# Graph layer: edge product split around its wait for attributes, and row numbers of the additions kept in a table

## The edit

TensorE waits for the turned attributes only behind the first block's 24 feature matmuls, in every group. In group 0 VectorE copies the attributes of group 1 out of PSUM in the third of four mish blocks instead of after the fourth. The row numbers of the additions go into a table with columns for all 40 tiles (in the place of `dst_pad`), so VectorE no longer waits for earlier additions before it writes them; GpSimd waits for these instead, copies the four columns of the group to `add_now`, and issues the additions from there.

```diff
+    add_row = place("add_row", [P, ET], I32, at_pad)
...
-    add_row = place("add_row", [P, GT], I32)
+    add_now = place("add_now", [P, GT], I32)
...
+            def stage_rows(g):
+
+                if past(16 * GT * g):
+                    pool.wait_ge(added, 16 * GT * g)
+                pool.wait_ge(add_row_ready, g + 1)
+                pool.tensor_copy(add_now, add_row[:, bass.ds(g * GT, GT)]).then_inc(add_staged, 1)
+
             def add_rows(g, j):
-                chosen, summed, before = to_count(g + 1), to_count(GT * g + j + 1), to_count(16 * (GT * g + j))
+                if j == 0:
+                    stage_rows(g)
+                staged, summed, before = to_count(g + 1), to_count(GT * g + j + 1), to_count(16 * (GT * g + j))
                 pool.wait_ge(pads_set, 3)
-                pool.wait_ge(add_row_ready, chosen)
+                pool.wait_ge(add_staged, staged)
...
-                    out=pre, out_offset=bass.IndirectOffsetOnAxis(ap=add_row[:, j:j + 1], axis=0),
+                    out=pre, out_offset=bass.IndirectOffsetOnAxis(ap=add_now[:, j:j + 1], axis=0),
...
             def w1_product(g):
                 pe.wait_ge(ft_split, XC * (g + 1))
-                pe.wait_ge(eat_ready, g + 1)
                 for mb in range(KC):
                     if past(NB * g + mb - KC + 1):
                         pe.wait_ge(vn_ready, NB * g + mb - KC + 1)
                     for c in range(XC):
                         w1_part(mb, c)
+                    if mb == 0:
+                        pe.wait_ge(eat_ready, g + 1)
                     w1e_part(mb)
...
                 dve.wait_ge(moved, g + 1)
-                if past(16 * GT * g):
-                    dve.wait_ge(added, 16 * GT * g)
-                dve.tensor_tensor(add_row, to_unread, dst_sum, ALU.add).then_inc(add_row_ready, 1)
+                dve.tensor_tensor(add_row[:, bass.ds(g * GT, GT)], to_unread, dst_sum, ALU.add).then_inc(add_row_ready, 1)
...
                         if c < XC:
                             ft_lo(1, c)
+                    if b == KC + 2:
+                        ea_out(1)
...
                 mish_blocks(0, KC, after_n=more)
-                ea_out(1)
```

More of the change, by code:

```diff
@@ L88, in gnn_kernel @@
     dst_all = place("dst_all", [P, ET], I32)
+    at_pad = at[0]
     dst_pad = place("dst_pad", [P, ET], I32)
+    add_row = place("add_row", [P, ET], I32, at_pad)
     dst_f = place("dst_f", [P, ET], F32)
@@ L231, in gnn_kernel @@
     moved = nc.alloc_semaphore("moved")
+    add_staged = nc.alloc_semaphore("add_staged")
     add_row_ready = nc.alloc_semaphore("add_row_ready")
```

## The computation

```python
edge_feat = jnp.concatenate([x[src], x[dst], edge_attr], axis=-1)
h = mish(edge_feat @ W1 + b1)
messages = mish(h @ W2 + b2)
agg = jax.ops.segment_sum(messages, dst, num_segments=x.shape[0])
u = mish(jnp.concatenate([x, agg], axis=-1) @ W3 + b3)
y = x + u @ W4 + b4
mu, var = mean(y), var(y)                       # of each row
ref = (y - mu) * rsqrt(var + 1e-5) * gamma + beta
out = layernorm(x + ref)
```

## The kernel as it stood

| | |
|---|---|
| time, median of 3 | 1106.01 us (1105.07 to 1107.74) |
| profiled execution | 1105.83 us, span 1104.0 us |
| TensorE busy | 1051.7 us (95%) |
| VectorE busy | 819.2 us (74%) |
| ScalarE busy | 701.7 us (64%) |
| GpSimd busy | 554.1 us (50%) |
| the 40 additions, on the chain that ended last | 5% |

### Its profile

One profiled execution on the slowest core, in us unless ns is written; L12 is line 12 of the kernel. 1 busy time (PEld: TensorE's weight loads), 2 busy tenths in 40 slices (PEclk: granted clock), 3 DMA queues, 4 the chain that ended last, 5 costly groups with the idle time before them and its releaser, 6 DMA issues.

```text
span 1104.0 us, 17289 instructions
## 1 busy us (share of the span) xinstructions
PE 1051.7 (95%) x5092; PEld 868.9 (79%) x5092; DVE 819.2 (74%) x1468; ACT 701.7 (64%) x1229; POOL 554.1 (50%) x791
## 2 busy tenths in 40 slices
PE   7979999999999999999985999999999999999994
PEld 6858878888888888888863788888888888888883
DVE  3775667676768585767643788898888988888876
ACT  3644545545455555555634778888878788888875
POOL 4320415142323223210125478787878787877787
PEclk8989999999999999999997899999999999999997
DMA  7799615141322223251238355555545555555321
GB/s 219 208 378 373 166 15 110 19 95 39 75 54 60 57 57 64 50 132 20 58 49 247 97 163 173 161 167 166 161 152 178 156 176 161 165 168 166 109 78 68
DMA packets 73425, 143.79 MB, mean 130 GB/s; under 512 B 8944, under 2 KB 9069, under 8 KB 73261
## 3 DMA queue, kind: packets, MB, share of 16 engines
q1 hardware_dynamic: 61226, 111.86, 32.0%
q0 software_dynamic: 12160, 31.46, 13.5%
HBM read 91.36 MB, written 51.94 MB: 130 GB/s over the span
## 4 chain that ended last, share of the span: by engine, by line
PE 80%; DMA 5%; DVE 4%; issue 3%; ACT 2%; POOL 2%; POOLq 0%; SPq 0%; DVEq 0%; ACTq 0%
PE ps L280 23%; PE ps L282 23%; PE ps L281 23%; DMA pre_table<-agg,add_row 5%; PE ps L935 3%; PE ps L904 3%; PE ps L708 2%; DVE n_buf L1318 1%; PE ps L786 1%; PE ps L787 1%; DVE n_buf L1309 1%; PE ps L743 1%; PE ps L742 1%; ACT e_buf L1005 1%; POOL rstd L564 0%
## 5 line engine op out<-in xcount | busy, mean ns | idle before, releaser
L469 POOL DMA_INDIRECT pre_table<-agg,add_row x40 | 68.2, 1705 | 316.1 <-PE ps L708 140.9
L280 PE MATMUL ps<-ft_hi,w_hi 128*128 128x500 f32 x320 | 127.2, 397 | 7.6 <-issue 6.9
L280 PE MATMUL ps<-w_hi,ut_hi 128*128 128x512 f32 x316 | 132.2, 418 | 2.3 <-DVE ut_lo L1528 2.3
L282 PE MATMUL ps<-ft_hi,w_lo 128*128 128x500 f32 x320 | 126.4, 395 | 0.0
L281 PE MATMUL ps<-ft_lo,w_hi 128*128 128x500 f32 x320 | 125.3, 392 | 0.0
L281 PE MATMUL ps<-w_lo,ut_hi 128*128 128x512 f32 x316 | 125.2, 396 | 0.0
L282 PE MATMUL ps<-w_hi,ut_lo 128*128 128x512 f32 x316 | 125.2, 396 | 0.0
L280 PE MATMUL ps<-xt_hi,w3a_hi 128*128 128x512 f32 (+1 forms) x320 | 123.7, 386 | 0.0
L282 PE MATMUL ps<-xt_hi,w3a_lo 128*128 128x512 f32 (+1 forms) x320 | 123.5, 386 | 0.0
L281 PE MATMUL ps<-xt_lo,w3a_hi 128*128 128x512 f32 (+1 forms) x320 | 123.4, 386 | 0.0
L527 POOL TENSOR_TENSOR x_again<-x_again,beta_row 128x512 f32<-128x512 f32 (+1 forms) x79 | 117.2, 1484 | 0.2
(11 more groups left out here) (131 smaller groups left out, 2819.8 us busy)
## 6 DMA issues: line engine op xcount, KB each, us to landing
pre_table<-b_row SPq DMA_DIRECT2D x20, 1024.0 KB, 5.4
x_row<-in_x SPq DMA_DIRECT2D x78, 256.0 KB, 4.1
x_again<-in_x SPq DMA_DIRECT2D x78, 256.0 KB, 2.8
pre_row<-pre_table SPq DMA_DIRECT2D x78, 256.0 KB, 4.2
out_rows<-o_row SPq DMA_DIRECT2D x78, 256.0 KB, 3.0
w_in<-in_L_gnn_W SPq DMA_DIRECT2D x5, 1024.0 KB, 7.4
ea_all<-in_edge_attr SPq DMA_DIRECT2D x1, 1125.0 KB
w3b_in<-in_L_gnn_W SPq DMA_DIRECT2D x1, 1024.0 KB, 27.1
```

Source lines behind the costliest of these rows:

```text
L280: pe.matmul(out_, lhs[0], rhs[0], start=first, stop=False)
L282: return pe.matmul(out_, lhs[1], rhs[0], start=False, stop=last)
L469: pool.indirect_dma_start(out=pre, out_offset=bass.IndirectOffsetOnAxis(ap=add_row[:, j:j + 1], axis=0), in_=agg[:, j, :], in_offset=None, ...
```

## Expected

Up to the node rows TensorE was taken to set the pace, busy nearly all the time from about 82 to 526 us. Gains of 8.7 + 1.4 + 2.1 = 12.2 us gave 1093.8 us, range 1091.0 to 1098.0.

## Measured

The kernel now needs 1.3% less time.

The changed kernel takes 1092.26 us (median of 4 runs, 1091.73 to 1093.38) against 1105.67 us for the kernel before in runs beside it: a ratio of 0.9873, 95% interval 0.9861 to 0.9886, or 13.4 us less. Its profiled span is 1090.9 us, 13.1 less.

A forecast was written before the change was run, and what follows sets the result against it.

The forecast's parts named there:

- The first term: Edge product of group 1: TensorE's idle time and slow first matmuls go, 6.92 + 1.81 = 8.7 us.
- The second term: Group 2: VectorE no longer stands still for the additions, so TensorE's wait for z_lo goes, 1.4 us.
- the condition that nothing else holds the stages behind: Up to the node rows: what TensorE gains early is kept if nothing else holds later stages; no size given.
- The third term: Tail: z_lo doesn't wait, GpSimd copies row numbers after the landing; last group's addition starts about 562.1, 2.1 us earlier.
- The strongest way to the other side: First groups bound by gathers and additions sharing DMA with table fill, staging 1 us in ten groups: about 1109 us; slower 0.02.
- A cost of GpSimd's copies in the groups ahead of the tail: Copies add about 1 us to each group's additions outside the tail, where GpSimd waits for TensorE anyway.

## Afterwards

### Why the prediction was right, and what it had not seen

Forecast were 1093.8 us, 12.2 us less; measured were 1092.26, 13.4 less. The main cause is that TensorE no longer stands idle before the edge product of the second group, and that the kernel keeps this time because VectorE no longer waits for the additions to the table in HBM before it writes the next row numbers. Most of the gain needs both: the moved wait and copy alone took 1105.85 us (0.9979 of before), the table of row numbers alone 1103.93 (0.9969), both together are at 0.9873, each against runs of the kernel before beside it.

- **The first term, 8.7 us for TensorE's stop before the edge product of group 1 and the slow matmuls behind it, was right**: the attribute matmuls of the group's second block start 8.96 us earlier, and the granted clock stays at 1.00 where it was 0.50. Ending nearly all of the stop needed only one of the two edits, the later wait and the earlier copy: with the wait put back to the front the kernel took 1093.69 us, with the copy put back to the end 1095.22.
- **The second term, 1.4 us for VectorE's wait for additions in group 2, was too small in the trace and mistaken in kind.** TensorE came 2.28 us earlier there: a second wait of 0.5 us, on the low parts of the turned rows, went too, and 0.4 us were not traced further. More important, the 1.4 us was the price of this wait in the old schedule. With the moved wait and copy alone TensorE waits 9.6 us at this place, so that removing the wait is worth far more once TensorE comes earlier. The prediction added the terms as if each stood by itself, on the condition that nothing else holds the stages behind; it did not say that the table is what meets this condition. That the sum came out is luck in so far: it did because both edits were in the change.
- **The third term, 2.1 us in the tail, was right**: the last group's first addition starts 1.89 us earlier beyond what was won before. GpSimd's copy and its issue took 0.19 and 0.75 us, as read from a like copy (0.18 us at 52.40 in the trace before, and 0.77 to the issue behind it). In the profiled executions of the other kernels with the table the time from group 2 to this addition is 1.7 and 1.9 us shorter in two, and only 0.7 in two in which TensorE's clock fell in the tail.
- **The strongest way to the other side, that additions and the filling of the table hold the first groups, named the mechanism that really acts, but left out that the table of row numbers disarms it.** With the fill lengthened by 4 of 20 pieces, the kernel with the moved wait and copy alone took 1117.28 us, 11.4 more than with the usual fill; the whole change took 1092.63, unchanged. In both the first addition moved by 11 to 12 us. In the kernel before, the first addition did not wait for the fill: at 122.38 us it follows the last gather after 0.30 us. With the moved wait and copy alone TensorE and the gathers came about 9 us earlier and the first addition only 1.7, as it then had to wait for the fill. The 1109 us put on this rival doesn't follow from its own terms: with the first two gains lost and 1 us more in each of ten groups it would be 1106.0 - 2.1 + 10, or about 1114.
- A cost of GpSimd's copies in the groups ahead of the tail doesn't show, as argued: TensorE has no wait from 74 to 535 us in the changed kernel.

### What to carry to other kernels

A wait in a profile is priced by how late its waiter arrived: here a wait of 1.4 us became one of 9.6 as soon as the work ahead got faster. Before adding the gains of two edits, ask what the next thing downstream waits for, and whether that source (here the filling of the table in HBM by DMA, which no addition had waited for before) moves with the engine that gets faster; if it doesn't, the gain is lost there unless that wait goes too. To see whether a transfer is on the path, lengthen it: some 11 us more of filling cost 11.4 us in the kernel without the table of row numbers and nothing in the one with it.

### What the runs showed of the hardware

The granted clock after a stop of about 2 us in the tail was not the same in each profiled execution. In the changed kernel TensorE stopped 2.07 us for the last message block and went on at full rate; with the table of row numbers alone it stopped 2.05 us at the same place and ran at half rate soon after, which delayed the last group's z rows by about 1.5 us. The windows behind the stop, first the changed kernel, then the table alone (PEclk is the third column from the end):

```profile
543.00:546.00 3.00, 3.00 (x13) 2.44 (x14) 2.45 (x8) 0.00 (x0) 0.73 (x1) 1.00 0.29 53
```

```profile
551.60:554.60 3.00, 3.00 (x8) 2.35 (x9) 2.50 (x7) 0.00 (x0) 0.63 (x1) 0.58 0.28 50
```

The kernel with the whole change but the copy of the attributes left at its old place shows the same dip (0.72 from 544 to 547 us). From the turn of the attributes in group 2 to the first addition of the last group, this kernel and the one with the table alone took 389.6 us, and the changed kernel 388.4. In the kernel before, TensorE stopped twice in the tail, for 2.06 us ahead of 554.18 and for 2.02 ahead of 562.02; it went on at full rate behind the first stop and at half rate soon behind the second:

```profile
554.00:557.00 3.00, 2.82 (x12) 2.31 (x13) 2.80 (x9) 0.00 (x0) 0.60 (x1) 1.00 0.31 54
...
564.00:566.00 2.00, 2.00 (x6) 1.60 (x5) 0.00 (x0) 0.00 (x0) 1.56 (x1) 0.50 0.00 0
```

What decides it was not tried, nor whether it makes up the 1.7 us between the fastest and the slowest run of the changed kernel; a single profile's tail should not be read finer than these 1.2 us.

The filling of the table in HBM also ended later when the gathers came earlier: its last piece was issued at 111.43 us in the changed kernel and at 108.06 in the one before. The Trainium skill, "Trainium Kernel Development and Optimization", section "Key Constraints", says that DMAs of all issuing queues run on the same 16 engines and interleave. The trace agrees: the DMA share is 1.04 from 68 to 78 us (1.02 to 1.03 before), so the engines are busy while the fill runs, and with gathers issued 8.9 us earlier, from 99.78 on and so during the fill, its last piece was issued 3.4 us later. That the one pushed the other back is read from the two traces and was not tested by itself.
